# One normalisation moved from VectorE to ScalarE at the start of an attention block, with its adds and loads in another order

**Trace summary.** One profiled execution on the slowest core, in us unless ns is written; L12 is line 12 of the kernel. 1 busy time (PEld: TensorE's weight loads), 2 busy tenths in 40 slices (PEclk: granted clock), 3 DMA queues, 4 the chain that ended last, 5 costly groups with the idle time before them and its releaser, 6 DMA issues. The chain is left out here.

```text
span 852.6 us, 9104 instructions
## 1 busy us (share of the span) xinstructions
PE 584.5 (69%) x2715; PEld 406.7 (48%) x2715; DVE 533.4 (63%) x1366; ACT 273.4 (32%) x480; POOL 560.9 (66%) x553
## 2 busy tenths in 40 slices
PE   2537999991354777768777776666845529999960
PEld 2425777771232444444444444333634416777750
DVE  6663343251889678888889887766368672433334
ACT  1112333320264636454545442210131213333310
POOL 1677777774269877979798979610003777777673
PEclk9999999995686889999999989775785559999995
DMA  9913555814004040404132231400021133555617
GB/s 314 395 43 114 153 159 153 243 43 123 0 1 111 0 111 0 111 7 105 30 83 62 50 81 32 95 16 0 1 83 36 50 99 95 150 159 159 202 38 203
DMA packets 79120, 83.35 MB, mean 98 GB/s; under 512 B 7540, under 2 KB 67619, under 8 KB 76000
## 3 DMA queue, kind: packets, MB, share of 16 engines
q1 hardware_dynamic: 70880, 66.49, 28.0%
q0 software_dynamic: 8192, 16.29, 5.6%
HBM read 53.90 MB, written 29.36 MB: 98 GB/s over the span
## 5 line engine op out<-in xcount | busy, mean ns | idle before, releaser
L868 PE MATMUL att_ps_u<-att_Y_S,constants 128*128 128x256 f32 x256 | 102.9, 488 | 85.7 <-DVE att_Y_S L1341 85.7
L868 PEld LDWEIGHTS att_ps_u<-att_Y_S,constants 128*128 128x128 f32 x256 | 44.4, 215 | 155.5 <-DVE att_Y_S L1341 152.6
L293 POOL DMA_INDIRECT dispatched_rows<-second_normalised,second_slot x64 | 69.2, 1082 | 59.6 <-DVE second_slot L535 41.3
L293 POOL DMA_INDIRECT dispatched_rows<-first_normalised,first_slot x64 | 68.5, 1070 | 39.6 <-DVE first_slot L535 21.6
L1357 DVE TENSOR_TENSOR att_Y_S<-att_ps_u,att_K_bar 128x256 f32<-128x256 f32 x128 | 54.0, 422 | 54.9 <-PE att_ps_u L868 54.8
L302 POOL DMA_INDIRECT expert_outputs<-second_y,second_put_rows x64 | 69.0, 1077 | 23.8 <-issue 18.3
L302 POOL DMA_INDIRECT expert_outputs<-first_y,first_put_rows x64 | 68.0, 1062 | 22.5 <-issue 19.0
L868 PE MATMUL att_ps_o<-att_Z_S,constants 128*128 128x256 f32 x256 | 81.7, 421 | 0.2 <-DVE att_Z_S L1351 0.2
L1359 DVE TENSOR_REDUCE att_ps_states<-att_Y_S 128x64 f32<-128x320 f32 x128 | 63.4, 495 | 4.4
L1341 DVE TENSOR_TENSOR att_Y_S<-att_Y_and_decay,att_ps_states 128x320 f32<-128x320 f32 x128 | 62.3, 487 | 5.0
L417 PEld LDWEIGHTS first_bank<-first_w,first_hT 128*128 128x128 f32 x512 | 59.5, 192 | 7.2 <-issue 7.2
(11 more groups left out here) (297 smaller groups left out, 1239.6 us busy)
## 6 DMA issues: line engine op xcount, KB each, us to landing
att_X_spread<-spread_columns SPq DMA_DIRECT2D x16, 1024.0 KB, 7.0
first_w<-in_L_ffn_w SPq DMA_DIRECT2D x32, 256.0 KB, 3.5
second_w<-in_L_ffn_w SPq DMA_DIRECT2D x32, 256.0 KB, 3.2
dispatched_rows<-first_expert_rows SPq DMA_DIRECT2D x4, 1024.0 KB, 8.8
expert_outputs<-first_expert_rows SPq DMA_DIRECT2D x4, 1024.0 KB, 15.6
first_expert_rows<-dispatched_rows SPq DMA_DIRECT2D x16, 256.0 KB, 4.3
second_expert_rows<-dispatched_rows SPq DMA_DIRECT2D x16, 256.0 KB, 4.0
second_normalised<-expert_outputs SPq DMA_DIRECT2D x8, 512.0 KB, 6.9
```

Of the source, the lines that this page charges most:

```text
L293: nc.gpsimd.indirect_dma_start(out=g.xe_dram, out_offset=bass.IndirectOffsetOnAxis(ap=R.slot[:, k, t:t + 1], axis=0), in_=xn[:, t, :], in_ ...
L868: return nc.tensor.matmul(out, w, x, start=start, stop=stop, skip_group_check=not (start and stop))
```

**Timings so far.**

| what | us |
|---|---|
| median of 3 runs | 854.17 |
| the profiled execution, its time | 854.66 |
| the profiled execution, its span | 852.6 |
| VectorE busy in the span | 533.4 |
| GpSimd busy in the span | 560.9 |
| ScalarE busy in the span | 273.4 |
| TensorE matmul busy in the span | 584.5 |
| 202 to 210 us: VectorE, ScalarE, GpSimd busy | 0.11, 0.00, 0.00 |
| 210 to 226.5 us: VectorE, ScalarE, GpSimd busy | 15.68, 2.20, 8.50 |
| 241.5 to 276 us: VectorE, ScalarE, GpSimd busy | 32.61, 16.37, 32.76 |

**Task.**

```python
x = x + 0.5 * ffn(layernorm(x))        # 8 experts, top 2, capacity 512 rows each
x = x + attn(layernorm(x))             # x: 8 x 512 x 128, 16 heads of width 8
x = x + 0.5 * ffn(layernorm(x))

def layernorm(x):
    m = mean(x); v = var(x)
    return (x - m) / sqrt(v + 1e-5)

def attn(x):                           # q, k, v, gamma, forget gate from x
    def step(S, t):
        S = S * exp(gk_t)
        sab = a_t @ S
        S = S + k_t * (sab + v_t)
        return S, q_t @ S
    ...                                # gate, layer norm, output projection
```

**Change tried.** The loads of the second rank's quarters 1 to 3 are issued at the start of the attention's block instead of at the end of the feed-forward's, and that block no longer drains GpSimd at its end. GpSimd's two adds wait until VectorE has added quarter 1. The first quarter is normalised on VectorE as before; the second to fourth on ScalarE, as scale times x plus an offset that VectorE computes in one small instruction. The fourth quarter's normalisation, transposes and copies move into block i = 0 (chunks 8 to 12), and its last transposes use another bank.

```diff
--- before.py
+++ after.py
@@ -105,6 +105,12 @@
 QT = NTILE // 4
 NY = 8
 POOL_TILES = 2
+
+
+def load_last_rows(g, sp, q):
+
+    sp.dma_start(by_time(g.projected, q), g.y_dram[T:2 * T, :].rearrange("(b q p) d -> p q b d", q=4, p=P)[:, q]
+                 ).then_inc(g.last_rows[q], 16)
 
 
 def by_time(t, q):
@@ -209,8 +215,8 @@
         zeroed = sem("zero_tile_made")
         xe_cleared = [sem(f"expert_rows_cleared{k}") for k in range(RANKS)]
         y_cleared = sem("outputs_cleared")
-        block = ctx.enter_context(nc.Block())
         first = load is not None
+        block = ctx.enter_context(nc.Block(no_gpsimd_drain=first))
 
         def quarter(q):
             return slice(QT * q, QT * (q + 1))
@@ -273,9 +279,7 @@
             for u in range(NY):
                 sp.wait_ge(scattered[u], 2 * NJ * 16)
             if first:
-                for q in range(4):
-                    sp.dma_start(by_time(g.projected, q),
-                                 g.y_dram[T:2 * T, :].rearrange("(b q p) d -> p q b d", q=4, p=P)[:, q]).then_inc(g.last_rows[q], 16)
+                load_last_rows(g, sp, 0)
             else:
                 for q in range(4):
                     sp.wait_ge(first_added, q + 1)
@@ -765,6 +769,7 @@
         norm_chain = sem("norm_chain")
         var_ready = sem("variance_ready")
         root_ready = sem("root_ready")
+        scaled = sem("scales_ready")
         rows_ready = sem("rows_normalised")
         turned = sem("rows_transposed")
         cols_ready = sem("columns_copied")
@@ -811,7 +816,7 @@
         block = ctx.enter_context(nc.Block(no_gpsimd_drain=True))
 
         turn_bank = [p1[0], p1[1], p2[0], p2[1], po[:, :, :].rearrange("p b t -> p (b t)"), p2[1],
-                     po[:, :, :].rearrange("p b t -> p (b t)"), p2[1]]
+                     po[:, :, :].rearrange("p b t -> p (b t)"), po[:, :, :].rearrange("p b t -> p (b t)")]
         K1 = {n: m + 1 for m, n in enumerate(("k", "q", "norm", "gamma", "f", "kinv"))}
         A1 = {n: m + 1 for m, n in enumerate(("k", "q", "norm", "gamma", "f"))}
         K2 = {n: m + 1 for m, n in enumerate(("v", "pa13", "pa2", "pb2", "pb0", "pb13", "og"))}
@@ -849,6 +854,8 @@
 
         @block.sync
         def _(sp):
+            for q in range(1, 4):
+                load_last_rows(g, sp, q)
             for j in range(NBK):
                 for h in range(2):
                     sp.wait_ge(halved, 2 * j + h + 1)
@@ -888,7 +895,7 @@
                 if n in (3, 5):
                     wait(pe, act2, pass2_count(0, "pb13") if n == 5 else 0)
                 if n >= 6:
-                    pe.wait_ge(cols_ready, n - 1)
+                    pe.wait_ge(cols_ready, 7 if n == 7 else 5)
                 for j in range(4):
                     ins = nc.tensor.transpose(turn_bank[n][:, P * j:P * (j + 1)], nrows[:, (n // 2) % 2, 4 * (n % 2) + j, :], g.c("ident"))
                 ins.then_inc(turned, 1)
@@ -935,7 +942,7 @@
                 project(p2[0], P, W.v, j).then_inc(pass2, 1)
 
             def pa13_pass(j):
-                pe.wait_ge(cols_ready, 4 if j == 0 else 8)
+                pe.wait_ge(cols_ready, 4 if j == 0 else 6)
                 if j:
                     pe.wait_ge(act2, pass2_count(j - 1, "pb13"))
                 pe.wait_ge(pa_ready, j + 1)
@@ -1031,8 +1038,10 @@
                                 turn(2)
                                 turn(3)
                             if i == -1:
-                                for n in range(4, 8):
-                                    turn(n)
+                                turn(4)
+                                turn(5)
+                        if i == 0 and c in (10, 12):
+                            turn(6 if c == 10 else 7)
                         if c == 15:
                             v_pass(b)
                     if exists(j):
@@ -1080,6 +1089,17 @@
             def root(n, s):
                 act.wait_ge(var_ready, n)
                 nc.scalar.activation(stat_work[:, 4, s], stat_work[:, 3, s], ACT.Sqrt).then_inc(root_ready, 1)
+
+            def normalise(q):
+
+                act.wait_ge(scaled, 1 if q == 1 else 2)
+                if q >= 2:
+                    act.wait_ge(turned, 2 * q - 2)
+                for b in range(NB):
+                    n = NB * q + b
+                    ins = nc.scalar.activation(nrows[:, q % 2, b, :], g.x[:, 4 * b + q, :], ACT.Identity,
+                                               bias=stat_work[:, 7, n:n + 1], scale=stat_work[:, 6, n:n + 1])
+                ins.then_inc(rows_ready, 1)
 
             def columns(n):
                 act.wait_ge(turned, n + 1)
@@ -1143,8 +1163,15 @@
                             act.wait_ge(act1, act1_count(b, "f"))
                             nc.scalar.activation(decay[:, b % 2, :, 0:1], f[:, b % 2, :, 0:1], ACT.Copy).then_inc(decay_begun, 1)
                         if c == 12 and i < 0:
-                            for n in ((2, 3) if i == -2 else range(4, 8)):
-                                columns(n)
+                            normalise(i + 3)
+                            columns(2 * i + 6)
+                            columns(2 * i + 7)
+                        if c == 8 and i == 0:
+                            normalise(3)
+                        if c == 10 and i == 0:
+                            columns(6)
+                        if c == 12 and i == 0:
+                            columns(7)
                     if exists(j):
                         if c == 3:
                             act.wait_ge(pass2, pass2_count(j, "pa13"))
@@ -1275,6 +1302,7 @@
                 G.tensor_tensor(by_time(g.x, q), by_time(g.x, q), rows, ALU.add).then_inc(pool_added, 1)
 
             pool.wait_ge(zero, 1)
+            pool.wait_ge(rank_added, 2)
             add_rank(2)
             add_rank(3)
             for i in range(-2, NBK):
@@ -1387,14 +1415,17 @@
                 s = slice(NB * quarters[0], NB * (quarters[-1] + 1))
                 scale_of_variance(nc, dve, link, stat_work[:, :, s], root_ready, n)
 
-            def normalise(q):
-                if q >= 2:
-                    dve.wait_ge(turned, 2 * q - 2)
-                for b in range(NB):
-                    n = NB * q + b
-                    ins = V.tensor_scalar(nrows[:, q % 2, b, :], g.x[:, 4 * b + q, :], stat_work[:, 0, n:n + 1], stat_work[:, 6, n:n + 1],
+            def normalise_first():
+                for n in range(NB):
+                    ins = V.tensor_scalar(nrows[:, 0, n, :], g.x[:, 4 * n, :], stat_work[:, 0, n:n + 1], stat_work[:, 6, n:n + 1],
                                           ALU.subtract, ALU.mult)
                 ins.then_inc(rows_ready, 1)
+
+            def offsets(quarters):
+
+                s = slice(NB * quarters[0], NB * (quarters[-1] + 1))
+                V.scalar_tensor_tensor(stat_work[:, 7, s], stat_work[:, 0, s], -1.0, stat_work[:, 6, s], ALU.mult, ALU.mult
+                                       ).then_inc(scaled, 1)
 
             V.memset(S[:, 0], 0.0).then_inc(zero, 1)
             dve.wait_ge(zero, 1)
@@ -1404,7 +1435,7 @@
             add_rank(0)
             statistics(1, (0,))
             scales(1, (0,))
-            normalise(0)
+            normalise_first()
             add_rank(1)
             statistics(2, (1,))
             for i in range(-2, NBK):
@@ -1424,11 +1455,10 @@
                             inverse_norms(b, 1)
                             if i == -2:
                                 scales(2, (1,))
-                                normalise(1)
+                                offsets((1,))
                             if i == -1:
                                 scales(3, (2, 3))
-                                normalise(2)
-                                normalise(3)
+                                offsets((2, 3))
                         if c == 13:
                             make_k(b, b % 2)
                         if c == 15:
```

**Effect.** Faster: a run takes 1.1% less time than it did.

| | us |
|---|---|
| changed kernel, median of 4 runs | 845.85 (844.95 to 847.63) |
| kernel before, median of 4 runs | 854.57 (853.88 to 859.34) |
| ratio to the kernel before | 0.9889, 95% interval 0.9849 to 0.9928 |
| the profiled execution: time, span | 847.63, 845.4 |
| busy: VectorE, GpSimd, ScalarE, TensorE matmul | 514.2, 562.5, 282.6, 593.5 |

The kernel is 8.7 us faster by the medians, 1.1%. VectorE's busy time falls by 19.2 us and ScalarE's rises by 9.2 us.

What follows compares the result with a forecast made beforehand. One chain through all engines at the attention's start was taken as the bound. Gains of 2.7 + 7.65 + 4.05 = 14.4 us, less about 1 us given back, led to 840.8 us, range 835.5 to 846.0.

Steps and rivals of the forecast that it cites:

- The start: At the attention's start, with one load instead of four ahead of the block's end, 2.7 us of load issue time goes.
- The collision of the first adds: With GpSimd's adds held back until the second quarter, VectorE's first eight adds take 2.19 us, not 9.84: 7.65 us gained.
- The give-back: About 1 us lost: GpSimd's moved adds overlap VectorE's second statistics and first inverse norms; the second quarter waits for ScalarE.
- The move to ScalarE: Sixteen normalisations leave VectorE ahead of the first state step; loop starts about 9 us earlier, GpSimd's chain lets 4.05 us count.
- The fourth quarter's transposes in the loop's first block: Transposes in block 0 of the state loop should fit into TensorE's idle time; no cost was given.
- The strongest way to the other side: Moved adds (8.6 us) delay VectorE's second statistics, ScalarE's scalings add about 5 us; all gain eaten, near 856 us.

**Why the prediction came out as it did.**

**What made the kernel faster.** The order at the attention's start did it, not the engine of the normalisations. With the early loads, the undrained block end and GpSimd's wait, but all normalisations left on VectorE, the kernel took 0.9890 of the time before (0.9866 to 0.9913); with the whole change it took 0.9889 (0.9849 to 0.9928), 845.85 against 854.57 us. A difference of up to some 3.9 us between these two would not show (an estimate from the widths of the intervals); at the start of the state loop's second block, in one execution of each, they differ by 0.31 us. The wait alone gave 0.9947, the earlier block end alone 0.9923; either of them lets VectorE's first eight adds run clear of GpSimd's, in 2.2 us instead of 9.84. By the start of that block they had gained 4.59 and 3.06 us alone and 7.24 us together. Which of the two carries more is not settled.

**The time** was forecast at 840.8 us, with 835.5 to 846.0 as the range. The direction was right and the range held the 845.85 us, 0.15 us below its upper edge; the sum of 13.4 us was too large by half. That it still held is luck in part: two of the terms failed, and the start brought more than was forecast.

**The start, forecast at 2.7 us.** It gave 3.8 us: VectorE's first add began 7.94 us after the first load was issued before, and 4.13 us after. The forecast took 2.7 us of issue time off and had the first load landed by then. The runs show another path: VectorE's first instruction of the block came 0.94 us after the load was issued instead of 6.90 us, and its first add then waited 2.07 us for the load to land. How much of it is the three loads that no longer stand ahead of the block's end, and how much GpSimd's drain, wasn't tried.

**The collision of the first adds, forecast at 7.65 us.** This term held to the hundredth: the eight adds went from 9.84 to 2.19 us. Together the two terms brought the end of the first normalisation 11.46 us forward.

**The give-back, forecast at about 1 us, is the first step that failed.** At GpSimd's first product of block 0, the first block of the state loop, only 7.89 us of the 11.46 were left, so 3.57 us had gone. GpSimd's adds had only been moved: now VectorE's seven small operations of the second statistics stood beside them and took 7.1 us (220.36 to 227.45) instead of 1.0 us (230.29 to 231.31 before). The forecast named this overlap and priced it, together with the second quarter's wait for ScalarE, at 1 us, with no row to work it out from. The chain had 3.6 us of slack up to ScalarE's root before (231.31 to 234.91), and became 6.1 us longer, so the root came 2.5 us later (10.93 us behind the end of the first normalisation instead of 8.43); the rest of the 3.57 us went behind it. ScalarE's root waited 1.26 us, TensorE stood for 2.25 us, and its passes behind that took up to 2.05 us instead of 1.13 us, since the granted clock was at the lower of its two levels (0.50 from 231 to 242 us; 1.00 in the same stretch before). Cutting GpSimd's adds to an eighth showed that this is the cause: the root no longer waited, the gap fell to 0.99 us, the passes up to the product took 1.02 to 1.13 us, and the product came 3.04 us sooner.

**The move to ScalarE, forecast at 4.05 us, is the second.** The forecast had the loop's start about 9 us earlier for the move and kept 4.05 us of it, by GpSimd: its chain runs without a break up to the products of the second block, and TensorE waits for them. That bound was there, TensorE stood for 2.90 us at it. What was wrong is that the chain would stay unbroken. The second quarter, normalised on ScalarE, came 1.07 us later than with that quarter left on VectorE, the passes behind it ran at the lower clock, and GpSimd waited 2.21 us for ScalarE's copies. That wait was gone with this quarter back on VectorE, and stayed, at 2.96 us, with GpSimd's adds cut to an eighth. GpSimd's products of the second block ended 72.48 us after the first load's issue, and 71.03 us with all normalisations on VectorE. So the first state step came 5.08 us sooner than with the normalisations on VectorE, 2.70 us of this went in the first four of the block's 16 chunks, where TensorE waits, and 2.07 us in the twelve behind them. The clock is not what differs there (0.79, and 0.80 with the normalisations on VectorE). With GpSimd's work now at other times against VectorE's, VectorE was held again: an operation over 128x64 elements took 1.25 us beside an instruction of GpSimd, and 0.19 us with the normalisations on VectorE, and its chunk became 1.43 us longer. At the second block 0.31 us was left. With the second quarter alone put back on VectorE, block 1 began 2.56 us sooner than in the changed kernel, but the timed ratio, 0.9882 (0.9863 to 0.9901), does not tell it from the changed kernel.

**The fourth quarter's transposes in the loop's first block** were forecast to fit into TensorE's idle time. In the changed kernel they did not quite. In the chunk with the first four of them (number 10) it took 2.89 us, and VectorE waited 1.08 us for TensorE; with the normalisations on VectorE, and the transposes out of the block, it took 2.27 us with a wait of 0.46 us. With GpSimd's adds cut to an eighth the transposes were still in the block, took 0.60 us instead of 0.96 at a granted clock of 1.00 (293 to 296 us; 0.70 over that chunk of the changed kernel), and the chunk took 2.27 us.

**The sum as measured**, at the start of the second block: 3.81 (start) + 7.65 (first adds) - 3.57 (give-back up to GpSimd's first product) - 0.34 (from there to the second block) = 7.55 us. The end of the state loop stands at 8.60 us, the medians at 8.7 us. Why the clock fell in just these stretches, beyond that a stand of TensorE came before, is open: it was not tried by itself.

**The strongest way to the other side**, the moved adds holding up VectorE's second statistics and ScalarE's root, named the right mechanisms, priced them at some 8.6 and 5 us, and so had the whole gain eaten (856 us). The runs that take one of them away each show 3.04 us for the moved adds, at GpSimd's first product, and 2.56 us for the second quarter on ScalarE, at the second block.

**The shared ports.** The Trainium skill, page "SBUF — State Buffer", section "Who interferes with whom", says that VectorE and GpSimd share a pair of ports under an exclusive lock, that an instruction of VectorE with two inputs in SBUF contends with a GpSimd instruction that reads SBUF, and that a `tensor_scalar` in its two-port mode contends with GpSimd, where whoever issues first holds the pair for its whole instruction. The trace agrees: three small operations of 128x8 elements, two with two inputs and one `tensor_scalar`, each ended 0.02 to 0.03 us behind an instruction of GpSimd; in which mode the `tensor_scalar` ran no run shows. By that rule, adds of GpSimd that are moved out of the way of one chain of VectorE put the cost on whichever chain they are moved beside.

**What to carry to other kernels.**

An instruction moved out of one collision lands beside other work: before moving it, look at which chain of the other engine stands there, count its small dependent operations, and price each as long as the instruction that it may have to sit out. Work taken off an engine ahead of a loop is worth only what the next engine in line can follow; if that one works without a break, also ask whether the move delays its inputs. Where several edits are made at once, the cheap ones of order may carry all of the gain: test the change with the large edit left out.

**What the runs showed of the hardware that had not been expected.**

- Small operations of VectorE are held until the instruction of GpSimd beside them ends. Operations over 128x8 elements that take 0.17 us alone took 1.84 to 2.32 us beside GpSimd's multiplications and additions over 128x1024 elements (1.91 to 2.35 us each). The statistics over one input next to them were not held: eight took 1.64 us beside GpSimd's first instruction (218.69 to 220.33) and 1.65 us before, without one.
- ScalarE's eight normalisations of 128x128 elements took 3.17 us in all three stretches, at 231.65, 260.07 and 291.74 us, with GpSimd busy all through the second and idle for most of the other two; VectorE needs 2.14 us for eight without GpSimd, and 16.93 us for sixteen beside it. The Trainium skill, page "SBUF — State Buffer", section "Who interferes with whom", says that ScalarE never waits for another engine there; the three equal times agree.
